# Four masked key copies on ScalarE: one block, or one behind each of four exponentials

**Profile.** One profiled execution on the slowest core, in us unless ns is written; L12 is line 12 of the kernel. 1 busy time (PEld: TensorE's weight loads), 2 busy tenths in 40 slices (PEclk: granted clock), 3 DMA queues, 4 the chain that ended last, 5 costly groups with the idle time before them and its releaser, 6 DMA issues.

```text
span 1276.9 us, 26197 instructions
## 1 busy us (share of the span) xinstructions
PE 1078.3 (84%) x6722; PEld 757.6 (59%) x6748; DVE 706.6 (55%) x1607; ACT 786.4 (62%) x1838; POOL 493.4 (39%) x915
## 2 busy tenths in 40 slices
PE   3658799999999999999988999999356737999990
PEld 3524455555555555555535888888334536888880
DVE  7766566776666676677644444434488911111114
ACT  3426677877888787787764555555465504656553
POOL 4048773333333323333241333333314772333333
PEclk9879999999999999999989999999767977999995
DMA  9921100000000000000033111111530112211116
GB/s 201 171 47 43 34 32 1 2 0 0 0 0 0 0 0 0 0 0 0 2 132 86 46 45 43 45 44 36 171 115 27 49 51 60 54 49 45 52 33 197
DMA packets 70862, 61.04 MB, mean 48 GB/s; under 512 B 7980, under 2 KB 61264, under 8 KB 70803
## 3 DMA queue, kind: packets, MB, share of 16 engines
q1 hardware_dynamic: 61494, 43.06, 14.6%
q0 software_dynamic: 8640, 16.93, 4.1%
q10 hardware_dynamic: 672, 0.36, 0.1%
HBM read 31.83 MB, written 29.41 MB: 48 GB/s over the span
## 4 chain that ended last, share of the span: by engine, by line
PE 67%; POOL 10%; issue 6%; ACT 5%; SPq 4%; DVE 4%; DMA 3%; ACTq 0%; POOLq 0%
PE psum L1341 11%; PE psum L1225 10%; PE psum L1322 10%; PE psum L1282 10%; POOL sorted_rows L1464 8%; PE psum L1211 5%; PE psum L1133 5%; PE psum L1135 4%; PE psum L1134 4%; PE psum L1305 3%; ACT pT L1040 2%; ACT kz L1008 2%; SPq L434 2%; PE psum L1285 2%; SPq L427 2%
## 5 line engine op out<-in xcount | busy, mean ns | idle before, releaser
L729 DVE TENSOR_REDUCE mpart<-psum 128x4 f32<-128x512 f32 x576 | 364.1, 686 | 176.4 <-PE psum L1285 98.3
L1040 ACT ACTIVATE pT<-psum 128x512 f32<-128x512 f32 (+3 forms) x768 | 338.6, 499 | 130.0 <-PE psum L1341 123.0
L1341 PE MATMUL psum<-qm,kz 128*128 128x512 f32 (+2 forms) x768 | 289.4, 406 | 9.7 <-ACT pT L1040 8.6
L1541 POOL TENSOR_SCALAR_AFFINE_SELECT pT<-pT 128x128 f32<-128x128 f32 x512 | 150.3, 304 | 336.3 <-ACT pT L1040 330.8
L1282 PE MATMUL psum<-kz,qs 128*128 128x512 f32 x576 | 236.2, 426 | 15.0 <-ACT qs L1011 11.8
L1488 POOL DMA_INDIRECT expert_rows<-yo,destf x142 | 137.8, 970 | 281.8 <-ACT yo L939 171.3
L1341 PEld LDWEIGHTS psum<-qm,kz 128*128 128x128 f32 x768 | 140.4, 191 | 75.9 <-ACT pT L1040 58.1
L1322 PE MATMUL psum<-pT,Vs 128*32 128x512 f32 (+3 forms) x1536 | 164.4, 500 | 14.6 <-POOL pT L1541 14.5
L1282 PEld LDWEIGHTS psum<-kz,qs 128*128 128x128 f32 x576 | 107.9, 190 | 111.2 <-DVE mpart L729 79.6
L634 DVE TENSOR_TENSOR gl<-psum,gh 128x128 fp32r<-128x128 f32 x142 | 41.4, 292 | 229.0 <-ACT gh L914 229.0
L1464 POOL DMA_INDIRECT sorted_rows<-rows,slot_i x128 | 129.6, 1012 | 74.9 <-issue 36.2
(11 more groups left out here) (213 smaller groups left out, 1653.6 us busy)
## 6 DMA issues: line engine op xcount, KB each, us to landing
sorted_rows<-pad_rows SPq DMA_DIRECT2D x2, 4615.0 KB, 42.2
xg<-sorted_rows SPq DMA_DIRECT2D x142, 65.0 KB, 1.8
yback<-expert_rows SPq DMA_DIRECT2D x16, 512.0 KB, 7.4
wst<-in_W SPq DMA_DIRECT2D x4, 1024.0 KB, 6.3
expert_rows<-yo,destf POOLq DMA_INDIRECT x142, 2.2
xres<-in_x SPq DMA_DIRECT2D x4, 512.0 KB, 8.7
sorted_rows<-rows,slot_i POOLq DMA_INDIRECT x128, 2.3
vraw<-in_w SPq DMA_DIRECT2D x1, 2048.0 KB, 11.7
```

Of the source, the lines that this page charges most:

```text
L729: nc.vector.reduce_max(mpart[:, :, i, jt], psum[:, bank, :].rearrange("p (j k) -> p j k", j=HPG), AX).then_inc(sem("ring_vec"), 1)
L1040: nc.scalar.activation(pT[:, (g % 4) * HPG + j, 0:width], psum[:, bank, skip:skip + width], ACT.Exp, scale=HD ** -0.5).then_inc(sem("exp_d ...
L1341: nc.tensor.matmul(psum[:, 4 + (NB * n + u) % SCORES, 0:width + skip], kz[n % 2][:, j, jt * P:(jt + 1) * P], qm[n % 2][:, q0 - skip:q0 + w ...
L1541: nc.gpsimd.affine_select(out=blk, in_=blk, compare_op=ALU.is_ge, fill=0.0, base=0, pattern=[[1, P]], channel_multiplier=-1).then_inc(sem( ...
```

**Old kernel.**

- measured time, median of 3: 1279.91 us (1278.62 to 1280.37)
- profiled execution, span: 1276.9 us
- TensorE matmul busy: 1078.3 us, 84%
- ScalarE busy: 786.4 us, 62%
- VectorE busy: 706.6 us, 55%
- the copies of keys, L1008: 128 of them, 77.5 us, 689 ns each
- granted TensorE clock, 100 to 640 us: 1.00

**Computes.**

```python
scores = jnp.einsum('bhqd,bhkd->bhqk', q, k) / jnp.sqrt(jnp.float32(HEAD_DIM))
scores = jnp.where(causal, scores, -jnp.inf)
attn = jax.nn.softmax(scores, axis=-1)
ctx = jnp.einsum('bhqk,bhkd->bhqd', attn, v)
```

**Modification.** The key transposes move from unit 6 to unit 4 (second half of the next iteration's keys) and from unit 34 to unit 32 (first half of the keys of the iteration after). Inside the iterations, ScalarE makes one copy in the unit of the transposes, and one behind each of the next three exponentials; the last signals that the bank is free. The three key and query units before the first iteration keep their block. Nothing is computed otherwise.

In the order of the ring, with the unit in brackets: before, k(6), A(7), o(7), A(9), A(10), and k(34), A(35), A(35), A(36), q(36). After: k(4), A(5), A(6), A(7), o(7), and k(32), A(33), A(34), A(35), A(35).

```diff
-                if u == 6 and nxt:
+                if u == 4 and nxt:
                     units.append((u, ("k", 1)))
...
-                if u == 34 and nxt2:
+                if u == 32 and nxt2:
                     units.append((u, ("k", 0)))
...
+                    def head(j):
+                        return nc.scalar.activation(kz[m % 2][:, j, r], psum[:, bank, :], ACT.Copy,
+                                                    scale=cst[:, C_HEAD + j:C_HEAD + j + 1])
+                    if n >= -1:
+                        head(0)
+                        return head
                     for j in range(HPG):
-                        last = nc.scalar.activation(kz[m % 2][:, j, r], psum[:, bank, :], ACT.Copy,
-                                                    scale=cst[:, C_HEAD + j:C_HEAD + j + 1])
+                        last = head(j)
...
+                    if opened is not None:
+                        head, j = opened
+                        last = head(j)
+                        opened = (head, j + 1) if j + 1 < HPG else None
+                        if opened is None:
+                            last.then_inc(sem("ring_sca"), 1)
                     for w, bank, idx in mine.get(u, ()):
-                        stack_unit(n, turn, w, bank, idx)
+                        assert opened is None
+                        head = stack_unit(n, turn, w, bank, idx)
+                        opened = (head, 1) if head is not None else None
```

More of the change, by code:

```diff
@@ L1016, in stack_unit @@
                 last.then_inc(sem("ring_sca"), 1)
+                return None
             a.wait_ge(sem("stacks_zeroed"), 1)
@@ L1025, in body @@
                 cn = Count(n, turn)
-                mine = {}
+                mine, opened = {}, None
                 for u, w in ring_units(n):
```

**Estimate beforehand.** TensorE was taken to set the pace in attention, busy 35.53 of 36.00 us an iteration. Fourteen iterations losing 1.1 + 1.7 us, about 39, trimmed to 38 us, led to a predicted 1318 us, range 1304 to 1328.

**Outcome.** Slower: a run takes 2.6% more time than it did.

The changed kernel takes 1314.39 us, median of 4 runs (1312.28 to 1318.97), against 1280.14 us (1278.62 to 1283.01) for the kernel before on the same chip. The ratio is 1.0259, 95% interval 1.0229 to 1.0289: slower by 34 us. The profiled execution of the kernel after, with a span of 1317.2 us, is the longest of its four, and that of the kernel before (1276.9 us) the shortest: the two profiles lie 40 us apart and not 34, so the lengths of this pair, summed over the whole kernel, overstate the change by about 6 us.

A forecast was written before the change was run, and what follows sets the result against it.

The forecast's parts named there:

- the bank and not the exponentials would decide: In attention, TensorE's in-order ring fills wait for the key's bank, now held until the fourth copy, behind exponential 7 near unit 7.
- no score product would wait for a late exponential any more: Near unit 7, the 0.47 us TensorE idles before a score product, because exponential 7 is late, goes away.
- the spreading is what removes them: Near unit 7, spreading the block of copies that makes exponential 7 late removes TensorE's 0.47 us wait.
- The loss at the output transposes: Unit 7: output transposes start some 1.6 us later; less the 0.47 us wait and slack, about 1.1 us lost per iteration.
- The loss at the score block: Unit 35: the second score fill moves by about 1.7 us, and with TensorE full afterwards nothing gives this back.
- all fourteen iterations to be like the steady one: Attention: both losses counted in fourteen iterations each, 14 x (1.1 + 1.7), about 39 us.
- the forecast had 38: Whole kernel: total loss of about 39 us, a bit less where waits behind it shrink: 38 us.

**Why the prediction was right, and where it was off.**

- Main cause. The time went into the hold of a PSUM bank. TensorE fills four banks by turns for work of other iterations, and a fill waits until the bank's last content has been read. With the four masked copies spread over four exponentials, the key half keeps its bank until 4.0 us after the first of these exponentials, and the fill that wants the bank next (the output transposes at one place of the iteration, a score block for the row maxima at the other) stops TensorE for 1.26 and 1.38 us in each steady iteration. TensorE was busy 35.1 of 35.6 us there and could give nothing back: the iteration grew to 37.8 us. With the bank freed by one plain copy and the masked copies still spread, the kernel took 1286.2 us instead of 1314.4, its iteration 35.7 us, and these waits were gone. This step, that the bank and not the exponentials would decide, was forecast and held.
- That no score product would wait for a late exponential any more was forecast and held: 5.0 us of such waits between 210 and 640 us became none. That the spreading is what removes them was not borne out: they go as well when the transposes are only moved two units earlier and the copies stay in one block.
- The loss at the output transposes was put at 1.1 us an iteration: a stall of 1.6 us, as four exponentials and four copies would end 4.1 us after their start, less the 0.47 us of the wait that goes and a little slack. The stall was 1.26 us, the row 3.96 us long, and TensorE came there 2.75 us after its start, where the kernel before has 2.58. That part of the iteration grew by 0.8 us (11.8 to 12.6).
- The loss at the score block was put at 1.7 us; the stall was 1.38 us, and that part grew by 1.4 (23.73 to 25.17). With only the second half of the keys moved and spread the kernel took 1293.9 us, and only the part with the output transposes grew, so the two add up.
- The step that was missing: the prediction took all fourteen iterations to be like the steady one and put the first and the last at nothing beyond that. In the profiled pair, which lies 40 us apart and not 34, the steady iterations give 27.8 of the 39.0 us by which attention ends later; 9.4 us arise in the first iterations and 1.8 in the last. In the first ones the diagonal masks on GpSimd stand between row scatters, and the granted clock of TensorE falls for a while: 0.96 from 100 to 215 us, where it was 1.00. That such a cost can arise without any stall on the bank was shown on the move alone: with the transposes two units earlier and the copies in one block the kernel took 1296.8 us, 16 us more than before, at a steady iteration of 35.7 us; with the scatters taken out of attention in both, the move cost 2.7 us. With the move alone and the scatters in their place, TensorE waited 15.7 us for the masks from 60 to 215 us instead of 11.4. In the changed kernel these waits did not grow (11.1 us), but those for key copies did, from 2.1 to 8.2 us, and the clock fell. How its 9.4 us divide was not separated; with the bank freed early 7.3 us were left there, at a granted clock of 0.94.
- The nearness of 1318 us to the 1314.4 is in part luck. Fourteen iterations at the measured 0.8 and 1.4 us give 31 us (an estimate from these lengths), where the forecast had 38; what the first and last iterations add to these lengths makes up the 3 us to the measured 34.
- In the 1.26 us of the stall, the score products of the two units behind it start only after the output transposes, at 353.64 us, though the exponentials that they wait for were done by 351.64. The Trainium skill has this in "PSUM — Partial Sum Buffer", section "Engine vs sequencer instructions": matmuls start and complete in program order. The trace agrees.
- With the move alone, 128x512 matmuls start 0.42 us apart behind waits of 1.96 and 1.32 us, at a granted clock of 0.55, and 0.23 us apart where it is 1.00. On the clock, the Trainium skill says in "TensorE: Matmul & The Clock Gate", section "What's actually happening", that the gate gives 1.2 GHz to an idle array and 2.4 GHz to a busy one. The trace agrees.
- The iteration with the bank freed early and the one with the move alone list no waits, and are still 0.1 and 0.2 us longer than before (35.65 and 35.74 against 35.56 us over twelve of them). TensorE counts as busy for 35.60 and 35.61 us of one, where it was 35.11. Why is open; a score matmul shows 0.39 us in the trace while the next starts after 0.23, so a delay below the difference would count as busy time and look like this.

**What to carry to other kernels.**

When a reader of a rotating buffer is broken up to let more urgent work through, count what then stands between the first and the last read, and compare it with the time until the fill that reuses the buffer is due: here 4.0 us against about 2.7, both from the first exponential of the row. If the reader has to be broken up, release the buffer first (one plain copy of 0.6 us, more work for an engine with slack) and break up only what no longer holds it. Here that took away the loss but won nothing: the kernel took 1286.2 us, against 1280.5 with the copies in one block. A shift of two units in a steady loop can cost more in the iterations around the loop, where other engines carry extra work, than inside it; read those stretches apart.

**What the runs showed that was not expected.**

- A wait of TensorE of 1 to 2 us on GpSimd in the first iterations came with a granted clock of 0.55 over the next 4.2 us, so that a delay of the start cost more than its own length: the first iterations took 10.6 us more, 4.3 of them in listed waits for masks, for a move whose steady cost is 0.2 us an iteration. In the kernel before, waits of 0.18 and 1.51 us at the same place left the clock at 1.00.
- Masked copies from PSUM between exponentials show 0.69 to 0.76 us each, where in a block they show 0.69. Yet a pair of 512-column exponential and copy repeats every 1.05 us, no more than the 1.08 us that the rows of before give (exponentials start 0.50 us apart, copies 0.58). The spread itself cost ScalarE nothing.
- The cost in the first iterations hangs on where the transposes of one half of the keys stand. With the second half alone moved the first iterations took 0.9 us more than before; in the four kernels that moved both halves it was 7 to 11 us.
